# Experts on whole fp32 weights and rows in place of bf16 parts, and slots cleared in 13 pieces

### Which function is being tuned?

```python
logits = jnp.einsum('btd,de->bte', X, Wg) + bg
topv, topi = jax.lax.top_k(logits, S)            # S = 2 of E = 8
w = jax.nn.softmax(topv, axis=-1)
xs = X[:, :, None, :] * w[..., None]
out = X
for e in range(E):                               # W1, W3: 256 x 1024, W2: 1024 x 256
    h = jax.nn.silu(xs @ W1[e]) * (xs @ W3[e])
    y = h @ W2[e]
    out = out + jnp.where((topi == e)[..., None], y, 0.0).sum(axis=2)
...
x = _layernorm(x + out)
```

### What does the change do?

The expert weights are laid out by the host as each partition reads them and stay fp32; the 96 pieces, their cast, subtraction and stores are gone from the layers, and so is the buffer for them. The experts' rows and hidden values stay fp32, and each product is one fp32 matmul. The slot array is cleared in 13 transfers of 5 rooms in place of 5 of 13, each issued after a named TensorE product of batch 0. All five issue orders are replaced.

```diff
-    "sp": """3x3 2x5 3x1 2x12 3x1 2x6 3x1 2x25 0x3 1x3 2x18 ...
+    "sp": """3x14 0x3 1x3 0x2 1x2 0x2 1x2 0x2 1x2 0x2 1x2 0x2 1x2 0x1 1x1 2x1""",
...
-        def sp_weights(sp):
...
         def sp_clear(sp):
-            share = ROOMS // 5
-            for i in range(5):
...
+        CLEARED_AFTER = ("n_k", "n_negT", "n_s3_3", "n_y", "n_qt0_0", "n_rw1_1", "n_rw3_1", "n_out", "d_v", "d_negT", "d_total",
+                         "f_out", "r_out")
+        share = ROOMS // len(CLEARED_AFTER)
...
+                st[0]["bk"].await_done(sp, name)
                 rooms = a["slots"][i * share * SLOTS:(i + 1) * share * SLOTS, :].rearrange("(n s) d -> n (s d)", s=SLOTS)
...
-        def act_weights(act):
-            for j in range(len(pieces)):
...
-                act.copy(e_parts[:, j % 2, HIGH], e_whole[:, j % 2]).then_inc(sem("e_high"), 1)
-
-        def pool_weights(pool):
...
-                pool.tensor_tensor(out=e_parts[:, j % 2, LOW], in0=e_whole[:, j % 2], in1=e_parts[:, j % 2, HIGH],
-                                   op=ALU.subtract).then_inc(sem("e_low"), 1)
...
-        w1 = [sb(f"e_w1_{i}", [P, 2, NC, HF], BF16) for i in range(2)]
+        w1 = [sb(f"e_w1_{i}", [P, NC, HF]) for i in range(2)]
...
-                            terms = [(c, *term) for c in range(NC) for term in TERMS]
-                            for j, (c, wp, xp) in enumerate(terms):
-                                last = pe.matmul(bank[b][:, col:col + SLOTS], w[:, wp, c, f * P:(f + 1) * P],
-                                                 xeT[u][:, xp, c, :], start=j == 0, stop=j == len(terms) - 1)
+                            for c in range(NC):
+                                last = pe.matmul(bank[b][:, col:col + SLOTS], w[:, c, f * P:(f + 1) * P],
+                                                 xeT[u][:, c, :], start=c == 0, stop=c == NC - 1)
...
-                        terms = [(f, *term) for f in range(FE) for term in TERMS]
-                        for j, (f, hp, wp) in enumerate(terms):
-                            last = pe.matmul(bank[6 + u][:, t * D:(t + 1) * D], h[u][:, hp, f, t * P:(t + 1) * P],
-                                             w2[u][:, wp, f, :], start=j == 0, stop=j == len(terms) - 1)
+                        for f in range(FE):
+                            last = pe.matmul(bank[6 + u][:, t * D:(t + 1) * D], h[u][:, f, t * P:(t + 1) * P],
+                                             w2[u][:, f, :], start=f == 0, stop=f == FE - 1)
...
-                    act.copy(xeT[u][:, HIGH].rearrange("p c s -> p (c s)"), bank[4 + u][:]).then_inc(th[u], 1)
+                    act.copy(xeT[u][:].rearrange("p c s -> p (c s)"), bank[4 + u][:]).then_inc(te[u], 1)
...
-                        dve.tensor_tensor(h32[b][:], bank[b][:, SLOTS:2 * SLOTS], silu[b][:], ALU.mult)\
+                        dve.tensor_tensor(h[u][:, f, :], bank[b][:, SLOTS:2 * SLOTS], silu[b][:], ALU.mult)\
                             .then_inc(hr[b], 1)
...
-    a["E1"], a["E2"], a["E3"] = f("L1_ffn_W1"), f("L1_ffn_W2"), f("L1_ffn_W3")
+    for n in (1, 2, 3):
+        w = f(f"L1_ffn_W{n}")
+        a[f"E{n}"] = w.reshape(E, w.shape[1] // P, P, w.shape[2]).transpose(0, 2, 1, 3)
```

More of the change, by code:

```diff
@@ L155 @@
 ORDERS = {
[L156 to L203, removed]
@@ L204 @@
-    "sp": """3x3 2x5 3x1 2x12 3x1 2x6 3x1 2x25 0x3 1x3 2x18 0x2 2x3 1x2 2x53 0x1 2x1 0x1 2x5 1x1 2x3 1x1 2x10 0x2 2x6 1x2 2x51 0x1
-    2x2 0x1 2x4 1x2 2x24 0x2 1x2 2x61 0x1 1x1""",
+    "pe": """1x2 0x3 1x2 0x1 1x1 0x2 1x2 0x1 1x2 0x1 1x1 0x1 1x8 0x1 1x6 0x3 1x12 0x5 1x3 0x18 1x14 0x12 1x7 0x44 1x2 0x7 1x2 0x2
+    1x8 0x3 1x20 0x1 1x7 0x1 1x2 0x2 1x3 0x2 1x1 0x2 1x1 0x2 1x2 0x1 1x2 0x3 1x2 0x2 1x2 0x2 1x1 0x11 1x3 0x3 1x2 0x2 1x2
+    0x4 1x16 0x2 1x4 0x1 1x2 0x1 1x1 0x7 1x1 0x2 1x2 0x1 1x6 0x1 1x1 0x5 1x1 0x7 1x4 0x1 1x2 0x3 1x6 0x2 1x1 0x2 1x3 0x2
@@ new lines @@
+    1x2 0x1 1x3 0x1 1x2 0x2 1x1 0x2 1x1 0x1 1x1 0x12 1x3 0x1 1x1 0x1 1x12 0x10 1x1 0x3 1x10 0x1 1x1 0x1 1x3 4x2 1x1 4x1
+    0x1 4x1 0x2 1x1 0x2 4x1 0x1 1x1 4x1 0x1 1x1 0x1 4x1 1x1 0x1 1x1 0x3 1x1 0x5 1x1 0x8 1x1 0x3 1x1 0x9 1x1 0x3 1x8 0x4
+    1x35 0x3 1x7 0x44 1x2 0x7 1x2 0x2 1x8 0x3 1x20 0x1 1x7 0x1 1x2 0x2 1x3 0x2 1x1 0x2 1x1 0x2 1x2 0x1 1x2 0x3 1x2 0x2 1x2
+    0x2 1x1 0x11 1x3 0x3 1x2 0x2 1x2 0x4 1x16 0x2 1x4 0x1 1x2 0x4 1x1 0x6 1x1 0x1 1x7 0x1 1x1 0x1 1x1 0x4 1x1 0x7 1x4 0x1
+    1x2 0x3 1x6 0x2 1x1 0x2 1x3 0x2 1x2 0x1 1x3 0x1 1x2 0x2 1x1 0x2 1x1 0x1 1x1 0x12 1x3 0x1 1x1 0x1 1x12 0x10 1x1 0x3
@@ new lines @@
+    1x10 0x1 1x1 0x1 1x3 4x1 1x1 4x1 0x1 4x1 0x2 1x1 0x2 4x1 0x1 1x1 4x1 0x1 1x1 0x1 4x1 1x1 0x1 1x1 0x3 1x1 0x5 1x1 0x15
+    1x1 0x3 1x1 0x5 1x1 0x6 1x8 0x4 1x42 0x41 1x2 0x7 1x2 0x2 1x8 0x3 1x20 0x1 1x7 0x1 1x2 0x2 1x3 0x2 1x1 0x2 1x1 0x2 1x2
+    0x1 1x2 0x3 1x2 0x2 1x2 0x2 1x1 0x11 1x3 0x3 1x2 0x2 1x2 0x4 1x16 0x2 1x4 0x1 1x2 0x4 1x1 0x6 1x1 0x1 1x7 0x1 1x1 0x1
+    1x1 0x4 1x1 0x7 1x4 0x1 1x2 0x3 1x6 0x2 1x1 0x2 1x3 0x2 1x2 0x1 1x3 0x1 1x2 0x2 1x1 0x2 1x1 0x1 1x1 0x12 1x3 0x1 1x1
+    0x1 1x12 0x10 1x1 0x3 1x10 0x1 1x1 0x1 1x3 4x1 1x1 4x1 0x1 4x1 0x2 1x1 0x2 4x1 0x1 1x1 4x1 0x1 1x1 0x1 4x1 1x1 0x1 1x1
@@ new lines @@
+    0x3 1x1 0x5 1x1 0x15 1x1 0x3 1x1 0x5 1x1 0x6 1x8 0x4 1x42 0x41 1x2 0x7 1x2 0x2 1x8 0x3 1x20 0x1 1x7 0x1 1x2 0x2 1x3
+    0x2 1x1 0x2 1x1 0x2 1x2 0x1 1x2 0x3 1x2 0x2 1x2 0x2 1x1 0x11 1x3 0x3 1x2 0x2 1x2 0x4 1x16 0x2 1x4 0x1 1x2 0x4 1x1 0x6
+    1x1 0x1 1x7 0x1 1x1 0x1 1x1 0x4 1x1 0x7 1x4 0x1 1x2 0x3 1x6 0x2 1x1 0x2 1x3 0x2 1x2 0x1 1x3 0x1 1x2 0x2 1x1 0x2 1x1
+    0x1 1x1 0x12 1x3 0x1 1x1 0x1 1x12 0x10 1x1 0x3 1x10 0x1 1x1 0x1 1x3 4x1 1x1 4x1 1x1 4x4 2x1 3x1""",
+    "dve": """1x4 0x5 1x2 0x1 1x5 0x5 1x1 0x4 1x3 0x2 1x5 0x2 1x8 0x1 1x2 0x10 1x17 0x1 1x1 0x15 1x1 0x1 1x10 0x10 1x5 0x1 1x3 0x33
@@ new lines @@
+    1x1 0x4 1x1 0x3 1x8 0x1 1x2 0x1 1x16 0x1 1x3 0x1 1x1 0x3 1x1 0x7 1x1 0x10 1x21 0x6 1x4 0x4 1x1 0x1 1x1 0x1 1x4 0x1 1x1
+    0x1 1x1 0x2 1x1 0x2 1x2 0x1 1x2 0x5 1x2 0x2 1x5 0x6 1x1 0x2 1x1 0x9 1x2 0x5 1x4 0x2 1x2 0x1 1x3 0x2 1x4 0x5 1x1 0x5
+    1x21 0x1 1x1 0x4 1x1 0x3 1x2 0x1 1x1 4x3 0x1 4x1 0x2 4x2 0x2 1x1 0x5 1x1 0x4 1x1 0x3 1x1 0x12 4x2 1x1 4x2 1x2 4x1 1x1
+    4x1 1x15 0x1 1x3 0x2 1x5 0x4 1x2 0x12 1x1 0x3 1x28 0x5 1x5 0x1 1x3 0x33 1x1 0x4 1x1 0x3 1x8 0x1 1x2 0x1 1x16 0x1 1x3
+    0x1 1x1 0x3 1x1 0x7 1x1 0x10 1x21 0x6 1x4 0x4 1x1 0x1 1x1 0x1 1x3 0x1 1x1 0x1 1x1 0x2 1x1 0x1 1x1 0x1 1x1 0x1 1x3 0x5
@@ new lines @@
+    1x2 0x2 1x5 0x6 1x1 0x2 1x1 0x9 1x2 0x5 1x4 0x2 1x2 0x1 1x3 0x2 1x4 0x5 1x1 0x5 1x21 0x1 1x1 0x4 1x1 0x3 1x2 0x1 1x1
+    4x3 0x1 4x2 0x2 4x2 0x2 1x1 0x5 1x1 0x4 1x1 0x3 1x1 0x12 4x3 1x1 4x2 1x2 4x1 1x1 4x1 1x15 0x1 1x3 0x2 1x1 0x5 1x1 0x1
+    1x5 0x14 1x1 0x5 1x35 0x1 1x1 0x32 1x1 0x4 1x1 0x3 1x8 0x1 1x2 0x1 1x16 0x1 1x3 0x1 1x1 0x3 1x1 0x7 1x1 0x10 1x21 0x6
+    1x4 0x4 1x1 0x1 1x1 0x1 1x3 0x1 1x1 0x1 1x1 0x2 1x1 0x1 1x1 0x1 1x1 0x1 1x3 0x5 1x2 0x2 1x5 0x6 1x1 0x2 1x1 0x9 1x2
+    0x5 1x4 0x2 1x2 0x1 1x3 0x2 1x4 0x5 1x1 0x5 1x21 0x1 1x1 0x4 1x1 0x3 1x2 0x1 1x1 4x3 0x1 4x2 0x2 4x2 0x2 1x1 0x5 1x1
@@ new lines @@
+    0x4 1x1 0x3 1x1 0x12 4x3 1x1 4x2 1x2 4x1 1x1 4x1 1x15 0x1 1x3 0x2 1x1 0x5 1x1 0x1 1x5 0x14 1x1 0x5 1x35 0x1 1x1 0x32
+    1x1 0x4 1x1 0x3 1x8 0x1 1x2 0x1 1x16 0x1 1x3 0x1 1x1 0x3 1x1 0x7 1x1 0x10 1x21 0x6 1x4 0x4 1x1 0x1 1x1 0x1 1x3 0x1 1x1
+    0x1 1x1 0x2 1x1 0x1 1x1 0x1 1x1 0x1 1x3 0x5 1x2 0x2 1x5 0x6 1x1 0x2 1x1 0x9 1x2 0x5 1x4 0x2 1x2 0x1 1x3 0x2 1x4 0x5
+    1x1 0x5 1x21 0x1 1x1 0x4 1x1 0x3 1x2 0x1 1x1 4x3 1x1 4x2 1x1 4x1 1x1 4x1 1x1 4x7 2x1 3x1""",
+    "act": """0x5 1x5 0x1 1x1 0x5 1x11 0x1 1x5 0x5 1x3 0x5 1x3 0x3 1x5 0x6 1x4 0x15 1x9 0x4 1x4 0x14 1x1 0x2 1x5 0x1 1x11 0x2 1x2
@@ new lines @@
+    0x9 1x1 0x1 1x9 0x3 1x2 0x4 1x1 0x8 1x12 0x11 1x6 0x5 1x5 0x5 1x10 0x1 4x2 1x1 4x3 0x10 4x1 0x1 4x1 1x1 4x1 0x5 4x1
+    1x4 0x5 1x5 0x6 1x1 0x3 1x10 0x3 1x15 0x12 1x9 0x4 1x4 0x14 1x1 0x2 1x5 0x1 1x11 0x2 1x2 0x10 1x8 0x1 1x2 0x2 1x2 0x4
+    1x1 0x8 1x12 0x11 1x6 0x5 1x5 0x5 1x10 0x1 4x1 1x1 4x4 0x10 4x1 0x1 4x1 1x1 4x2 0x5 4x1 1x4 0x5 1x5 0x9 1x6 0x3 1x8
+    0x2 1x12 0x10 1x9 0x4 1x4 0x14 1x1 0x2 1x5 0x1 1x11 0x2 1x2 0x10 1x8 0x1 1x2 0x2 1x2 0x4 1x1 0x8 1x12 0x11 1x6 0x5 1x5
+    0x5 1x10 0x1 4x1 1x1 4x4 0x10 4x1 0x1 4x1 1x1 4x2 0x5 4x1 1x4 0x5 1x5 0x9 1x6 0x3 1x8 0x2 1x12 0x10 1x9 0x4 1x4 0x14
@@ new lines @@
+    1x1 0x2 1x5 0x1 1x11 0x2 1x2 0x10 1x8 0x1 1x2 0x2 1x2 0x4 1x1 0x8 1x12 0x11 1x6 0x5 1x5 0x5 1x10 0x1 4x1 1x1 4x9 2x1
+    3x1""",
+    "pool": """1x2 0x2 1x1 0x1 4x3 0x3 1x3 0x2 1x2 0x2 1x2 0x6 1x6 0x3 1x1 4x4 0x2 1x2 4x1 1x2 4x2 0x3 1x3 0x2 1x2 0x2 1x2 0x6 1x6
+    0x3 1x1 4x3 0x2 1x2 4x1 1x2 4x2 0x3 1x3 0x2 1x2 0x2 1x2 0x6 1x6 0x3 1x1 4x3 0x2 1x2 4x1 1x2 4x2 0x3 1x3 0x2 1x2 0x2
+    1x2 0x6 1x6 0x2 1x2 4x4 2x1 3x1""",
+    "sp": """3x14 0x3 1x3 0x2 1x2 0x2 1x2 0x2 1x2 0x2 1x2 0x2 1x2 0x1 1x1 2x1""",
@@ L275 @@
 HALVES = (slice(0, M), slice(M, P))
-TERMS = ((HIGH, HIGH), (HIGH, LOW), (LOW, HIGH))
 SQUARE, WIDE = (F32, PAIRS, M), (F32, PAIRS, M + DH0)
@@ L453, in layers_kernel @@
         small = sb("small", [P, 64])
```

(100 more changed lines are left out.)

27 lines of the change are left out of this document (1 added, 26 removed).

### What does the profiler show before the change?

The page is one execution under the profiler, slowest core; times in us unless marked ns, Lnnn a source line. Parts: engine busy times, 40 slices in busy tenths (PEclk is TensorE's granted clock), DMA queues, the critical chain, the costliest instruction groups (busy, mean ns, idle before and its releaser), DMA issues. The chain is left out here.

```text
span 1774.7 us, 46865 instructions
## 1 busy us (share of the span) xinstructions
PE 1425.9 (80%) x19778; PEld 1180.1 (66%) x19778; DVE 1047.1 (59%) x2443; ACT 648.6 (37%) x1410; POOL 411.4 (23%) x452
## 2 busy tenths in 40 slices
...
GB/s 262 176 179 172 24 63 37 48 61 98 27 37 38 86 34 49 62 62 29 76 23 77 67 70 63 14 38 72 12 25 150 234 210 241 244 217 209 244 196 107
DMA packets 86997, 183.33 MB, mean 103 GB/s; under 512 B 8481, under 2 KB 66977, under 8 KB 77089
## 3 DMA queue, kind: packets, MB, share of 16 engines
...
HBM read 140.93 MB, written 58.21 MB: 112 GB/s over the span
## 5 line engine op out<-in xcount | busy, mean ns | idle before, releaser
L2163 PE MATMUL m_bank<-e_xT,e_w 128*128 128x256 bf16 x2208 | 246.7, 274 | 0.5 <-DVE e_xT L2232 0.5
L718 PE MATMUL bank<-arena 64*64 64x64 f32 (+2 forms) x6400 | 225.0, 230 | 12.9 <-issue 5.7
L2163 PEld LDWEIGHTS m_bank<-e_xT,e_w 128*128 128x128 bf16 x2208 | 216.9, 98 | 27.0 <-DVE e_xT L2232 0.9
L1919 POOL TENSOR_TENSOR e_parts<-e_whole,e_parts 128x512 bf16<-128x512 f32 x96 | 112.2, 1174 | 528.9 <-ACT e_parts L1913 528.9
L718 PEld LDWEIGHTS bank<-arena 64*64 64x64 f32 x6400 | 218.8, 141 | 22.4 <-issue 12.6
L2245 DVE TENSOR_TENSOR e_h<-m_bank,e_silu 128x256 f32<-128x256 f32 x184 | 78.1, 424 | 203.2 <-ACT e_silu L2206 203.2
L2175 PE MATMUL m_bank<-m_xT,e_h 128*128 128x256 bf16 x1104 | 124.1, 273 | 0.0
L2206 ACT ACTIVATE e_silu<-m_bank 128x256 f32<-128x256 f32 x184 | 70.6, 384 | 125.5 <-PE m_bank L2163 125.4
L2175 PEld LDWEIGHTS m_bank<-m_xT,e_h 128*128 128x128 bf16 x1104 | 108.0, 98 | 12.3
L973 ACT COPY arena<-bank 128x320 f32<-128x320 f32 (+1 forms) x96 | 37.4, 392 | 158.9 <-PE bank L718 158.5
L2084 POOL DMA_INDIRECT tokens<-e_y,e_ids x46 | 71.5, 1555 | 89.6 <-ACT e_y L2214 80.2
...
## 6 DMA issues: line engine op xcount, KB each, us to landing
...
```

The source lines that it names most:

```text
L718: last = pe.matmul(b[r, p * width:(p + 1) * width], lhs[r, 4 * g + p, :], rhs[r, 4 * g + p, :], start=True, stop=True)
L1919: pool.tensor_tensor(out=e_parts[:, j % 2, LOW], in0=e_whole[:, j % 2], in1=e_parts[:, j % 2, HIGH], op=ALU.subtract).then_inc(sem("e_low" ...
L2163: last = pe.matmul(bank[b][:, col:col + SLOTS], w[:, wp, c, f * P:(f + 1) * P], xeT[u][:, xp, c, :], start=j == 0, stop=j == len(terms) - 1)
```

### What were the times without the change?

| what | value |
| --- | --- |
| time, median of 3 (lowest to highest) | 1784.19 us (1779.15 to 1788.57) |
| profiled execution: time / span | 1776.62 us / 1774.7 us |
| granted TensorE clock, mean | 0.909 |
| busy: TensorE, its weight loads | 1425.9 us (80%), 1180.1 us (66%) |
| busy: VectorE, ScalarE, GpSimd | 1047.1 us, 648.6 us, 411.4 us |
| read from and written to memory | 140.93 MB, 58.21 MB |

### What did the forecast say?

TensorE was taken to bound the expert stage, while no engine was full in the layers' window from 600 to 800 us. The sum was 1784 + 115 (experts) - 50 (layers) = 1849 us, range 1798 to 1895.

### Did it help?

The kernel now needs 3.5% more time.

The kernel after takes 1848.01 us in the median of 10 runs (1841.37 to 1855.18), before 1784.39 us in 10 runs: the ratio is 1.0354, with a 95% interval of 1.032 to 1.0387. The forecast was 1849 us. Its profiled execution took 1853.7 us, 5.7 us over its median, and that of before 1776.62 us, 7.8 us under its own; so the two traces are 77 us apart where the medians are 64 us apart, and a term read from the traces has to be set against the medians.

What follows compares the result with a forecast made beforehand.

Steps and rivals of the forecast that it cites:

- The experts: Expert stage, bound by TensorE: 48 fp32 matmuls a tile at 0.43 us replace 144 bf16 ones; some 115 us more.
- What VectorE and ScalarE were spared in the expert stage: Expert stage: work taken off these engines is not on the path, since TensorE never waits for them.
- The weights: Expert weights: as many bytes to load as before, with more time to arrive.
- The layers: Layers: an estimated 50 us come back, less than a third of the 171, new issue orders included.
- the 171 us: Layers: 96 subtractions on GpSimd, 112.2 us, and 96 casts on ScalarE, 59.3 us, all removed.
- The clearing: Paced clearing of the slots: counted as nothing.
- One step: Layers: only removed pieces that stood ahead of an operation for which TensorE or VectorE waited come back.
- The other side: Layers: nearly all 171 us stood on the path, ending at 1728 us; faster by over 0.5% had chance 0.10.

### Why was the prediction right?

**The experts, forecast as 115 us more, cost 113 us.** The forecast counted the matmuls of a tile, 144 in bf16 against 48 in fp32, and took the price of each from records of the same shape in the profile of before: 0.109 us for a bf16 matmul, 0.43 us for an fp32 one. Afterwards the middle of the stage showed 0.43 us, with TensorE busy without a gap at the full granted clock of 1.00. This is the main cause of the slower kernel: one fp32 matmul costs as much as four bf16 ones, and it replaced three. With the old layers kept whole and only the experts on fp32 the kernel took 1899.9 us, 115 us over before. One run with the experts' products with W1 and W3 cut into halves of 128 columns, with twice the weight loads, took only 8 to 11 us more, so the price is nearly that of the moving columns alone. The Trainium skill, on the page "FP8 and Floating Point Precision", section "TensorE Precision Notes", says that true FP32 takes four passes through the array. The trace agrees: 0.43 us is four times 0.109.

**What VectorE and ScalarE were spared in the expert stage was worth nothing,** as forecast. They lost the work on the parts, VectorE from 41 to 15 us busy in 100, and TensorE, which bounds the stage, had not waited for them. The weights, as many bytes, arrived in time: TensorE stood idle for 0.0 us before the experts' fp32 matmuls.

**The layers, forecast to gain 50 us, gained 50 us by the medians** (113 less the 64 that the kernel became slower), though the two profiled executions alone show 36. The size was right, and the grounds only in part. The forecast held that of the 171 us of casts and subtractions, which made the weights' bf16 parts, only pieces that stood ahead of an awaited operation come back, together with whatever the new issue orders give, and did not divide the 50 us between them. No row gave the 50 us, so that it came out this close is luck. The runs divided it: with the fp32 experts and the parts taken out, but the old orders kept, the kernel took 1872.1 us, 28 us less than with the parts, a sixth of the 171; the new orders gave another 24 us, to 1848.0 (24 and 28 us by the ratios to before). The clearing gave nothing, as forecast, since with it put back to the start the kernel took 1845.8 us against 1848.0.

**One step had the wrong mechanism.** The forecast took GpSimd's subtractions to cost something only where they stood in an awaited queue. They also stretched VectorE's own operations. In the kernel with the fp32 experts and the old layers, with the subtraction cut to one column and all else kept, a VectorE operation on two SBUF tensors fell from 517 to 284 ns, one on a single SBUF tensor from 430 to 174, one that read a bank stayed at 684, and VectorE's busy time in the layers fell from 848 to 827 us. The kernel went from 1899.9 to 1885.6 us by the medians of four runs each; by the ratios it is 9 us, and the intervals overlap, so its gain in time is not clear of the noise. The Trainium skill, on the page "SBUF — State Buffer", section "SBUF: two separate sides", says that VectorE and GpSimd share a pair of ports as an exclusive lock, which a VectorE operation needs in a two-port mode, or with two SBUF inputs beside a GpSimd operation that reads SBUF. The trace agrees for the second kind, which lost 14 of the 21 us, and in that operations that read a bank are not stretched. The other 7 us fell in operations on a single SBUF tensor, and no run shows in which mode these ran. So the work of an engine with slack, 315 of 1300 us busy, was not free for its neighbour.

**The other side,** that nearly all of the 171 us stood on the layers' path and the kernel would end at 1728 us, did not come: with the parts taken out, 24 to 28 us came back. No engine was full there, and most of the pieces filled time in which ScalarE and GpSimd had nothing to do.

Two things stay open. The casts were not separated from the loads and stores of the pieces; together they are worth some 13 to 16 us. And the new orders gave their 24 us with TensorE's idle time in the layers nearly unchanged (236 against 233 us, the slots cleared at the start in both) and its granted clock at 0.93 in place of 0.90; what in the orders goes with the higher clock was not tried.
